# Four buffers of x with the bias added in place, and another order of routing, ranks and the product with gamma

**Profile.** How to read it: one execution, slowest core, us unless ns; L and a number is a source line. 1 busy time by engine, 2 the same in 40 slices (tenths; PEclk the granted TensorE clock), 3 DMA queues, 4 the chain that set the end, 5 groups by cost and what they waited for, 6 DMA issues and landing times.

```text
span 1105.2 us, 29495 instructions
## 1 busy us (share of the span) xinstructions
PE 915.5 (83%) x9185; PEld 582.1 (53%) x9185; DVE 777.7 (70%) x1970; ACT 687.1 (62%) x1402; POOL 686.0 (62%) x1018
## 2 busy tenths in 40 slices
PE   5789999889889889889889888688887888998850
PEld 2334444344444434444444443477877878998750
DVE  2878788888888888888888888534433453467754
ACT  1477777767677667668667677344645634556552
POOL 6334558677677686686686685365465445457774
PEclk9899999989999999999999899699999999999985
DMA  8542453453463452443434421431222222265515
GB/s 212 169 135 86 149 175 115 133 175 103 148 187 94 157 158 78 152 124 102 150 117 121 129 71 42 131 80 59 64 62 69 63 67 72 67 206 181 172 49 171
DMA packets 169383, 132.54 MB, mean 120 GB/s; under 512 B 52938, under 2 KB 155377, under 8 KB 169104
## 3 DMA queue, kind: packets, MB, share of 16 engines
q1 hardware_dynamic: 156880, 112.48, 33.7%
q0 software_dynamic: 8704, 17.06, 4.6%
q10 hardware_dynamic: 3648, 1.12, 0.5%
HBM read 71.55 MB, written 61.15 MB: 120 GB/s over the span
## 4 chain that ended last, share of the span: by engine, by line
PE 52%; DVE 22%; issue 11%; POOL 8%; ACT 3%; DMA 2%; another core or an unknown queue 1%; SPq 0%; ACTq 0%; DVEq 0%; POOLq 0%
PE ring L1204 12%; PE ring L1188 11%; DVE negmax L1235 11%; PE ps_v L1124 7%; PE ring L1061 5%; PE ring L1092 4%; PE ring L1107 2%; PE ps_m L938 2%; DVE mhl L1252 2%; POOL probs L637 2%; DVE rt L1306 2%; PE ps_m L960 2%; ACT probs L769 1%; POOL rows_d L651 1%; PE ps_m L949 1%
## 5 line engine op out<-in xcount | busy, mean ns | idle before, releaser
L1235 DVE TENSOR_REDUCE negmax<-ring 128x2 f32<-128x1024 f32 (+3 forms) x512 | 406.8, 815 | 69.8 <-PE ring L1107 60.0
L769 ACT ACTIVATE probs<-ring 128x768 f32<-128x768 f32 (+1 forms) x384 | 336.5, 880 | 153.4 <-PE ring L1061 141.5
L637 POOL TENSOR_SCALAR_AFFINE_SELECT probs<-probs 128x512 f32<-128x512 f32 x256 | 163.9, 643 | 196.2 <-ACT probs L769 192.2
L887 ACT ACTIVATE vpad<-ring,b_s 128x128 f32<-128x128 f32 x576 | 164.4, 370 | 153.8 <-PE ring L1188 107.3
L674 POOL DMA_INDIRECT y_d<-vpad,xs x144 | 148.2, 1029 | 144.6 <-DVE vpad L1519 95.2
L1124 PE MATMUL ps_v<-probs,vpad 128*32 128x512 f32 (+3 forms) x2048 | 194.3, 468 | 4.8 <-POOL probs L637 4.8
L1188 PE MATMUL ring<-vpad,w_t 128*128 128x128 f32 x1152 | 158.4, 281 | 37.7 <-issue 37.5
L1204 PE MATMUL ring<-qarea,vpad 128*128 x1152 | 159.4, 282 | 14.3 <-ACT vpad L887 7.2
L1188 PEld LDWEIGHTS ring<-vpad,w_t 128*128 128x128 f32 x1152 | 142.0, 194 | 45.3 <-issue 45.1
L1204 PEld LDWEIGHTS ring<-qarea,vpad 128*128 128x128 f32 x1152 | 141.4, 193 | 23.2 <-issue 20.4
L651 POOL DMA_INDIRECT rows_d<-xn,slot x128 | 129.8, 1014 | 25.7 <-issue 23.9
(11 more groups left out here) (181 smaller groups left out, 1230.2 us busy)
## 6 DMA issues: line engine op xcount, KB each, us to landing
kside<-qk_d SPq DMA_DIRECT2D x32, 512.0 KB, 6.4
qk_d<-qarea SPq DMA_DIRECT2D x32, 384.0 KB, 3.0
xs<-rows_d SPq DMA_DIRECT2D x144, 66.0 KB
qk_d<-qarea SPq DMA_DIRECT2D x32, 256.0 KB, 2.5
qarea<-qk_d SPq DMA_DIRECT2D x16, 512.0 KB, 7.3
qodd<-qk_d SPq DMA_DIRECT2D x16, 512.0 KB, 6.9
probs<-y_d SPq DMA_DIRECT2D x16, 512.0 KB
xin<-L_attn_x SPq DMA_DIRECT2D x16, 256.0 KB, 3.1
```

Source lines behind the costliest of these rows:

```text
L637: pool.affine_select(out=diag, in_=diag, pattern=[[0, 4], [1, P]], compare_op=ALU.is_ge, fill=0.0, base=0, channel_multiplier=-1).then_inc ...
L769: nc.scalar.activation(of_unit(h // 2, part), ring[:, 2 * part % 3, :, (0, P, P)[part]:S], ACT.Exp, scale=SCALE).then_inc(sem("exp_done"), 1)
L887: ins = nc.scalar.activation(ht[:, n % 4, c, :], ps_a[:, n % 4, c * P:(c + 1) * P], ACT.Gelu_apprx_tanh, bias=b1_s[:, bass.ds(e, 1), c:c + ...
L1235: ins = nc.vector.tensor_reduce(negmax[:, n // 6 % 2, qb, s:s + 2], ring[:, (2 * n + 1) % 3, :, c0:c0 + nk], AX.X, ALU.max, negate=True)
```

**Starting point.**

| what | before |
|---|---|
| time, median of 3 runs | 1107.35 us (1105.81 to 1108.24) |
| time of the profiled execution | 1107.06 us |
| its span in the profile | 1105.2 us |
| PE (TensorE) busy | 915.5 us, 83% |
| DVE (VectorE) busy | 777.7 us, 70% |
| ACT (ScalarE) busy | 687.1 us, 62% |
| POOL (GpSimd) busy | 686.0 us, 62% |
| chain that ended last | PE 52%, DVE 22%, issue 11%, POOL 8% |
| mean granted TensorE clock | 0.945 of full speed |

**Computes.**

```python
def attention(x, Wq, Wk, Wv, Wo, bo):
    Q, K, V = to_heads(x @ Wq), to_heads(x @ Wk), to_heads(x @ Wv)
    scores = jnp.einsum('bhqd,bhkd->bhqk', Q, K) * scale
    scores = jnp.where(causal_mask, -1000000.0, scores)
    attn = jnp.einsum('bhqk,bhkd->bhqd', softmax(scores), V).reshape(b, s, 128)
    return attn @ Wo + bo

def ffn(x, gamma, beta, Wg, W1, b1, W2, b2):
    xn = (x - mu) / jnp.sqrt(var + 1e-05) * gamma + beta
    combine, idx = top2_gate(xn, Wg)          # 2 of 8 experts for each row
    for e in range(8):
        h = gelu(xn @ W1[e] + b1[e])
        out += gates[e] * (h @ W2[e] + b2[e])
    return x + out

x = layernorm(x + attention(x, ...))
x = layernorm(x + ffn(x, ...))
```

**Change tried.** x gets four buffers in place of two, and the separate buffer of x plus bias (xbo) goes; the GpSimd adds the bias in place, in step 10 in place of step 13, after the transposition of x and without a wait for the output product. The load of x waits until the residual sum that last read its buffer is done. Two of the 18 routing operations stay at the end of an iteration, in place of six, and the others follow at the head of the next one, in its halves 0 to 14, in place of 0 to 10. The rank product moves from step 4 to step 6, the product with gamma from step 7 to step 6, the scatter of rows from steps 6 to 13 to steps 8 to 15. Waits at the transition to the experts follow from that.

```diff
@@ -126,8 +126,7 @@
         left = qarea[:, 14:18].rearrange("p r n -> p (r n)").bitcast(F32).rearrange("p (w n) -> p w n", w=2)
         probs = sb("probs", [P, 4, 6 * S])
         vpad = sb("vpad", [P, 2, QB, NH, 32])
-        xin = sb("xin", [P, 2, QB, D])
-        xbo = sb("xbo", [P, 2, QB, D])
+        xin = sb("xin", [P, 4, QB, D])
         xt = sb("xt", [P, 2, S])
         ucp = sb("ucp", [P, S])
         urec = sb("urec", [P, QB, 8])
@@ -181,7 +180,7 @@
         w1_t = sb("w1_t", [P, 2, F])
         b1_s = sb("b1_s", [P, E, FC])
         b1_r = sb("b1_r", [E * FC, P])
-        b2_b = xin[:, :, :, :].rearrange("p a q d -> p (a q) d")
+        b2_b = xin[:, 0:2].rearrange("p a q d -> p (a q) d")
         xs = sb("xs", [P, RING, ROW])
 
         values_of = [vpad[:, k].rearrange("p b h c -> p (b h c)") for k in range(2)]
@@ -240,7 +239,7 @@
                 13: ("mT", 1, 0), 14: ("uT", 0, 0)}
 
 
-        LG_STEP, RK_STEP = 12, 4
+        LG_STEP, RK_STEP = 12, 6
 
 
         def spare_of(b, back):
@@ -361,9 +360,8 @@
             if not b.exists(NB):
                 return
 
-            need(sp, sem("xbo_ready"), 1, i, 1, sem("sp_passed"))
-            need(sp, ready("xT"), 1, i, 1, sem("sp_passed"))
-            sp.dma_start(xin[:, b.parity], x_rows[bass.ds(b.value * S, S), :].rearrange(
+            need(sp, freed("wo"), 1, b, -3, sem("sp_passed"))
+            sp.dma_start(xin[:, b.value % 4], x_rows[bass.ds(b.value * S, S), :].rearrange(
                 "(i p) d -> p i d", p=P)).then_inc(sem(f"x_in{b.parity}"), 16)
 
         def store_parts(sp, b, what):
@@ -457,8 +455,8 @@
 
 
                 if part == 0:
-                    sp.wait_ge(sem("xbo_ready"), NB)
-                    sp.wait_ge(ready("xT"), NB)
+
+                    sp.wait_ge(freed("wo"), NB - 2)
                     sp.dma_start(b2_b, b2.unsqueeze(0).broadcast_to([P, E, D])).then_inc(sem("experts_in"), 16)
                 else:
                     sp.wait_ge(sem("experts_out"), 16 * E)
@@ -511,7 +509,7 @@
                             store_attention(sp, i.plus(-1))
                         if h == 10:
                             load_attention(sp, i.plus(-1))
-                        if h == 9 and i.value == NB + 2:
+                        if h == 10 and i.value == NB + 2:
                             pad_ends(1)
                         for n in expert_steps(i, h):
                             load_tile(n + AHEAD)
@@ -639,26 +637,25 @@
                                            channel_multiplier=-1).then_inc(sem("masked"), 1)
                     if i.plus(2).exists(NB) and h in (4, 12):
                         low_parts(i.plus(2), int(h == 4))
-                    if rb.exists(NB) and 7 <= h <= 9:
-                        make_rows(pool, rb, h - 7)
-                    if late.exists(NB) and 6 <= h <= 13:
-
-                        q, k = (h - 6) // 2, (h - 6) % 2
-                        if h == 6:
+                    if rb.exists(NB) and h in (6, 8, 9):
+                        make_rows(pool, rb, (6, 8, 9).index(h))
+                    if late.exists(NB) and 8 <= h <= 15:
+
+                        q, k = (h - 8) // 2, (h - 8) % 2
+                        if h == 8:
                             need(pool, sem("rows_sent"), 16 * TOPK * QB, late, 0, sem("pool_passed"))
                             need(pool, sem("slot_ready"), 1, late, 1, sem("pool_passed"))
                             need(pool, sem("xn_ready"), 1, late, 1, sem("pool_passed"))
                         pool.indirect_dma_start(
                             rows_d, bass.IndirectOffsetOnAxis(ap=slot[:, late.parity, k, q:q + 1], axis=0),
                             xn[:, late.parity, q, k, :], None).then_inc(sem("rows_sent"), 16)
-                    if nxt.exists(NB) and h == 13:
-
-                        need(pool, freed("wo"), 1, prev, 1, sem("pool_passed"))
-                        need(pool, sem(f"x_in{nxt.parity}"), 8, nxt, 16 - 8 * nxt.parity, sem("pool_passed"))
-                        if not i.loop and i.value < 0:
+                    if nxt.exists(NB) and h == 10:
+
+                        need(pool, ready("xT"), 1, nxt, 1, sem("pool_passed"))
+                        if i.value < 0:
                             pool.wait_ge(sem("weights_in"), 16 * WEIGHTS)
-                        pool.tensor_tensor(xbo[:, nxt.parity], xin[:, nxt.parity], across(bo_b[:], QB),
-                                           ALU.add).then_inc(sem("xbo_ready"), 1)
+                        x_of = xin[:, nxt.value % 4]
+                        pool.tensor_tensor(x_of, x_of, across(bo_b[:], QB), ALU.add).then_inc(sem("xbo_ready"), 1)
                     if prev.exists(NB) and h == 14:
 
                         need(pool, sem("x2_ready"), 1, prev, 0, sem("pool_passed"))
@@ -707,6 +704,7 @@
 
 
                     need(pool, ready("nT"), 1, b.plus(-1), 0, sem("pool_passed"))
+                    need(pool, sem("rows_sent"), 16 * TOPK * QB, b, -16 * TOPK * QB, sem("pool_passed"))
                     pool.tensor_copy(xn[:, b.parity, :, :, D].bitcast(I32), dest[:]).then_inc(sem("xn_steps"), 1)
                     need(pool, sem("xn_steps"), 4, b, 2, sem("pool_passed"))
                     pool.tensor_tensor(xn[:, b.parity, :, 0, 0:D], xc[:], across(bet_b[:], QB),
@@ -860,7 +858,7 @@
                         need(act, sem("route"), ROUTE, rb, 2)
                         nc.scalar.activation(terms[:, :, 0:E], rt[:, 1], ACT.Exp, bias=tiny[:, :]).then_inc(
                             sem("gate_exp"), 1)
-                if h == 1 and i.plus(-3).exists(NB):
+                if h == 3 and i.plus(-3).exists(NB):
                     need(act, sem("route"), ROUTE, i.plus(-3), 7)
                     nc.scalar.activation(terms[:, :, E], rv[:, 3], ACT.Exp).then_inc(sem("gate_exp"), 1)
 
@@ -928,7 +926,7 @@
                     if b2_.exists(NB):
                         need(pe, freed(n2), PER[n2], b2_, place2 + 1)
                         break
-                if not i.loop and i.value >= NB and (name, i.value) in (("uT", NB), ("nT", NB + 1)):
+                if not i.loop and i.value >= NB and (name, i.value) in (("aT", NB), ("nT", NB + 1)):
 
                     pe.wait_ge(sem("route"), ROUTE * (i.value - 3) + 17)
                 stages[name](b, place).then_inc(ready(name), 1)
@@ -940,7 +938,7 @@
 
             def st_xT(b, place):
                 need(pe, sem(f"x_in{b.parity}"), 8, b, 16 - 8 * b.parity)
-                return tr(lambda q: xin[:, b.parity, q, :])
+                return tr(lambda q: xin[:, b.value % 4, q, :])
 
             def st_kT(b, place):
                 need(pe, freed("xT"), 1, b, 1)
@@ -1008,7 +1006,7 @@
                     if h == LG_STEP and i.value == NB:
                         pe.wait_ge(freed("wo"), NB)
                     elif h == RK_STEP and i.value == NB:
-                        pe.wait_ge(freed("uT"), 2 * NB - 1)
+                        pe.wait_ge(freed("uT"), 2 * NB)
                     elif h == RK_STEP:
                         pe.wait_ge(freed("lg"), b.value + 1)
                 if h == LG_STEP:
@@ -1376,6 +1374,10 @@
                             need(dve, ready("lg"), 1, rb, 1)
                             V.tensor_copy(lg[:], spare_of(rb, 2)[:, 0:QB * E].rearrange(
                                 "p (q e) -> p q e", e=E)).then_inc(freed("lg"), 1)
+                        if at == 13 and prev.exists(NB) and i.value == NB:
+
+                            divide(prev, 1, False)
+                            divide(prev, 1, True)
                         if at == 2 * RK_STEP + 1:
                             if not i.loop and late.value == FIRST[1]:
                                 next_segment()
@@ -1389,13 +1391,13 @@
                             maximum(mb, mu + 2, half)
                         if h % 4 == 0 and not half:
                             split_max(gb, gg, True)
-                        if at >= 26:
+                        if at in (26, 27):
                             route(rb, at - 26)
-                        if at < 9:
-                            route(late, 6 + at)
-                        if at == 10:
+                        if at < 13:
+                            route(late, 2 + at)
+                        if at == 14:
                             route(late, 17)
-                        if at == 11:
+                        if at == 15:
                             rows_of(late)
                         if at == 0 and nxt.value == 0:
                             second_part(nxt, 1)
@@ -1403,7 +1405,7 @@
                         if i.plus(2).exists(NB) and at in (7, 23):
                             second_part(i.plus(2), int(at == 7))
                         if prev.exists(NB):
-                            if at == 13:
+                            if at == 13 and i.value < NB:
                                 divide(prev, 1, False)
                                 divide(prev, 1, True)
```

(8 more changed lines are left out.)

**Effect.** New time over old: 1.0084, so slower.

The change made the kernel slower: 1115.9 us median of 10 runs (1114.04 to 1118.53) against 1107.33 us (1101.92 to 1109.81) of the kernel before, a ratio of 1.0084 with a 95% interval of 1.0066 to 1.0101. The profiled execution took 1117.82 us, with a span of 1116.1 us.

What follows compares the result with a forecast made beforehand. The prediction took the TensorE, busiest in the attention iterations, to be held up by a late VectorE. From 1107.35 us it took 20 us of freed VectorE time and added 3 us for the expert start: 1090 us, range 1076 to 1104.

Steps and rivals of the forecast that it cites:

- the sum: Whole kernel: 1107.35 us less 20 us of gain plus 3 us at the expert stage's start, giving 1090 us.
- 20 us of freed VectorE time: Attention iterations: about half of 43 us of VectorE time freed over 16 batches was expected to reach the end.
- 3 us for the start of the experts: Start of the expert stage: the rank product now waits for a division, taking 3 us off the gain.
- the sentence on the other side: Attention iterations: denser head collides anew, later scatter holds up GpSimd masks; some 1115 us; chance of slower 0.12.
- the denser head: Step 6: ranks, divisions and gamma together collide anew by 1.5 us per batch; with later scatter, some 1115 us.
- the gate product and the cast of the maxima stood still under the bias and the product with gamma: Attention iterations: VectorE operations last until GpSimd's end; moving those frees 1.55 + 1.17 = 2.7 us per batch.
- The sizes: Attention iterations: 2.7 us of VectorE time freed per batch, 43 us over 16 batches.
- about half of the freed time would reach the end: Attention iterations: of 43 us freed, about half shortens the kernel; the rest becomes wait for ScalarE and TensorE.

Runs made afterwards that it cites:

- the x part alone: The kernel before with only four buffers of x, the bias added in place in step 10 and the changed load of x: 1088.15 us, ratio 0.9865.

**Why the prediction was wrong.**

**The main cause of the slowdown is the scatter of rows, moved two steps later on the GpSimd.** It puts two of a batch's eight scatters, 1.0 to 1.1 us each, into steps 14 and 15, where the GpSimd's queue has no gap. The one of step 14 stands ahead of the mask of step 15: that mask is done 8.4 us after the batch's statistics, and 7.1 us after them when the last two scatters are taken elsewhere. So the queue, shortened by the bias that left it, is as long again as in the kernel before (8.3 us). The TensorE now waits for that mask at the head of the next iteration: 18.3 us of 400 in place of 0.4, since the VectorE no longer holds it up before. The rstd chain, which the GpSimd works off between that scatter and that mask, is not the path: with it put ahead of the scatter of step 14 the ScalarE's wait for it fell from 21.9 to 14.7 us of 400, but the wait for the masks stayed (21.2 us) and so did the time (1117.48 against 1104.59 us). With the later scatter alone the kernel before rose by 1.64% (1120.61 against 1101.78 us); put on top of the four buffers of x it brought the ratio from 0.9865 to 1.0091, which is 1.0091 / 0.9865 = 1.023; and with the last two scatters taken to steps 1 and 3 of the next iteration the changed kernel ran at 1085.51 us, a ratio of 0.9838, in place of 1.0084.

**The step that failed is the sum.** It took 20 us of freed VectorE time off 1107 us and added 3 us for the start of the experts. It had no term for the GpSimd, although the scatter stood in the diff as moved and the timeline showed the GpSimd without gaps at the end of an iteration: the later scatter was put at nothing, without a reason, and on top of the four buffers of x it measured 2.3%, some 25 us. The scatter appeared only in the sentence on the other side, as holding up the masks, with a time of 1115 us for it and the denser head together; the measured time is 1115.9 us. Half of that sentence was right. Its other half, new collisions at the head of the iteration, was not what happened, so that its number came so near is luck: with routing, ranks and gamma left in their old steps, x and scatter moved as in the change, the ratio is 1.0091, that of the change.

**That the gate product and the cast of the maxima stood still under the bias and the product with gamma was right.** With four buffers of x and the bias in its new step, and nothing else moved, the gate product (the first product of the routing) fell from 1729 to 458 ns on average, and what it kept above 0.18 us it spent under a scatter. The cast of the maxima in step 8 fell from 1.43 to 0.19 us once gamma stood elsewhere. The gate product of before ended 0.08 us behind the bias (492.24 against 492.16), and 0.08 to 0.12 us behind it in 11 of the 13 iterations from 190 to 720 us; the cast of step 8 ended 0.08 us behind gamma (474.01 against 473.93). Both operations of the GpSimd have two inputs of 512 elements per partition and take 1.28 us. Two inputs alone do not do it: in the changed kernel the gate product took 0.18 us inside a 1.68 us operation of the GpSimd with two inputs of 8 elements per partition. What in the two engines makes the difference was not shown. The sizes were too large: I took the new step of the bias to be free of such operations, and there it met the cast of the maxima in step 12, which took 1.67 us in place of 0.35 (482.93 in before). The VectorE's busy time fell by 24.9 us over the kernel, not by 43.

**That about half of the freed time would reach the end can't be read so simply.** In the changed kernel the TensorE's wait for the VectorE did fall, from 41.5 to 9.9 us in 400 us, and the waits for the masks (0.4 to 18.3) and for the exponentials of the ScalarE (1.0 to 11.5) took back 28.4 of these 31.6 us. But with the four buffers of x alone, and the bias in its new step, the VectorE was busy as long per iteration as before (36.2 against 36.4 us), and the kernel was 1.35% faster all the same. The changed kernel with its last two scatters out of the way, which has the four buffers and the moved routing, had less VectorE work (34.6 us) and was not measurably faster than that (0.9838 against 0.9865, with overlapping intervals). What counted is not how much the VectorE is busy but how the TensorE stands still at the turn of the iteration, and at which clock it goes on.

**The granted clock is a large part of what the scatter costs, and the sum had no term for it.** Behind the stall at 502 us of the changed kernel the TensorE was granted half of full speed for some 3.4 us. Over nine iterations with the same matmuls, the later scatter alone made an iteration of the kernel before 1.80 us longer; 1.73 us of that are busy time of the TensorE, at a mean clock of 0.90 in place of 0.95, and 0.07 us idle time. On top of the four buffers of x it cost 2.33 us, 1.83 of them busy time (0.93 in place of 1.00). The four buffers alone gave back 1.66 us, 1.42 of them busy time (1.00 in place of 0.95). In the change as a whole the two nearly cancel in the clock, which is 0.95 as before; of the 0.67 us that an iteration grew 0.46 are idle time. With the last two scatters taken out of the changed kernel an iteration lost 2.02 us, 1.44 of them idle time. So the price is paid in both, in waits and in clock. That the stall brings the clock down is read from their order in the traces; no run held the one and varied the other. Which part of the move of x spares the clock, the gate product no longer blocked at the turn or the bias taken out of the GpSimd's queue there, was not tried either.

**The 3 us for the start of the experts were not shown.** From the last mask to the end, the profiled executions of all seven kernels take 396 to 406 us, with no order by the change (402.7 before, 406.1 after). The changed kernel's span is 10.9 us longer, 3.3 us of it before the first mask, 4.2 in the attention stretch and 3.4 behind it. The two outer parts are single executions, and no run here isolates them. So it stays open whether the start of the experts cost anything.

**What to carry to other kernels.**

In a software pipeline, price a moved operation on the engine that runs it, at the place where it lands: list what that engine has in its queue there, whether it has gaps, and which result behind the moved operation another engine waits for at the turn of the iteration. When a change bundles several moves, time them apart; here one group of moves gave 1.35%, one move took more than that, and the rest gave nothing that could be measured. Busy time taken off an engine is worth nothing as such, if a stall of the TensorE at the same place remains. And compare the TensorE's busy time for the same work, not only its waits: here a large part of what a move cost stood there, beside a lower granted clock.

**What the runs showed of the hardware that I had not expected.**

Under an indirect scatter of the GpSimd the gate product and the cast took longer as well, not only under the bias and gamma. In the kernel before a cast took 0.19 us with no GpSimd operation beside it (463.33); that of step 12 took 0.35 us and ended 0.06 us behind a scatter (482.93 + 0.35 against 482.24 + 0.98). With the x part alone the gate product, 0.17 us at 395.48, ahead of the scatter, took 0.48 to 0.52 us in 11 of the 13 iterations from 190 to 720 us, and each time it ended within 0.05 us of the end of a scatter (VectorE and GpSimd timeline of that kernel, one of them):

```profile
517.86 0.98 POOL L648 DMA_INDIRECT rows_d<-xn,slot  x1 [0.17 <-issue]
```

```profile
518.36 0.51 DVE L1302 SCALAR_TENSOR_TENSOR rt<-rt,wtab 128x32 f32<-128x32 f32 x1
```

In the kernel after, the cast of step 12 began at 486.69 under a scatter that ended at 486.98, and went on until the bias, from 487.01 to 488.30, was done as well: it ended at 488.36, behind two GpSimd operations that followed each other within 0.03 us. The gate product of before, which began at 490.37, ahead of the bias at 490.88, began under a scatter too, that of 489.86 to 490.84. The sum of the PSUM result and x, in contrast, took 676 to 693 ns in all 32 instances of before and after, the 11 of before among them that ran almost wholly beside a scatter (484.38 to 485.06 beside 484.05 to 485.02). The reductions of 128x256 scores out of PSUM took 0.41 us where a scatter covered more than half of one (10 of them in before, 230 to 630 us), and 0.41 to 0.42 us in 39 without a scatter.

One GpSimd operation with two inputs did not hold the gate product up. In the kernel after, it took 177 to 196 ns inside an operation of the rstd chain that has two inputs of 8 elements per partition, in all 12 iterations from 190 to 670 us; one of them:

```profile
498.30 1.68 POOL L687 TENSOR_TENSOR rs<-rs,halfneg 128x8 f32<-128x8 f32 x1
```

```profile
499.02 0.18 DVE L1304 SCALAR_TENSOR_TENSOR rt<-rt,wtab 128x32 f32<-128x32 f32 x1
```

The granted clock followed the stalls: in the kernel after, the TensorE was busy 1.14 and then 0.48 us of two windows of 2 us, at 1.00 of full speed, and the windows behind them were granted 0.84, 0.50 and 0.81 of it. From 230 to 630 us, in windows of 0.5 us, the kernel before shows ten such drops and the one after nine, each some 3.4 or 6.8 us at half of full speed; with the x part alone there is one, and the mean was 1.00. The total of the TensorE's idle time does not tell the two apart: 4.69 us per iteration before, at a clock of 0.95, and 4.46 with the x part alone, at 1.00.
